# Feed-forward stage in pairs of batches, condition rows spread by TensorE, loads of x first, counts per batch in own banks

### Which function is being tuned?

```python
# layer 0: top-k mask of softmax(x) * side * cond, then a feed-forward of the 0/1 mask
adj = (side * cond) * softmax(x) / 16;  diagonal = -inf;  picked = top-2560 per batch
x = x + fp16(gelu(picked @ W0.T + bias0) @ W1.T + bias1)
# layer 1: causal 4-tap convolution with the condition rows, ternary weights, 8-bit activations
h = conv(x, cond) + b
x = x + bitlinear(gelu_tanh(bitlinear(h, w1)), w2)   # bitlinear: rows scaled to 127 and rounded, weights in {-1,0,1}
# layer 2: GRU over 256 steps, soft mixture of experts;  layer 3: block attention, layer norm, sparse experts
```

### Which lines change?

- First phase: the four loads of x are issued first; `cond` comes as one row, by ScalarE's queue, and two matmuls with ones spread it over the partitions; `side` is folded into the row scale, and GpSimd's eight `outer` products go. `maxima` of all batches run before the first score. The expert mixing (`eaw`, `mix`, `deltas`) and the index decoding move behind the search. Each batch's count above the threshold is summed in a bank of its own, so `pick(b)` waits for its own count alone; ScalarE takes square roots and tie copies by turns. The low part of w1 moves into the second phase, that of w0 is done in halves.
- Second phase: written out without a loop, for two batches at a time: 512 columns for each `widen` and `narrow` matmul, gelus of 512 columns, both gelus of layer 0 ahead of the tanh gelus. The first tap and the conversions to bf16 go to ScalarE; the rounding constant is taken off in ScalarE's copies out of PSUM, after fp32 transposes. Results go straight into `x2_tok`.
- Third phase: GpSimd builds each pair of one-hot rows just before its first use, in the first 32 steps.

```diff
-            sp.dma_start(eaw[:, :], A["eaw"]).then_inc(s_eaw, 16)
...
-            sp.dma_start(cond_rows[:, :, :], A["cond_rows"].partition_broadcast(P)).then_inc(s_rows, 16)
+            for b in range(B):
+                rows_in(b)
...
-            for i in range(NT):
-                pool.tensor_scalar(outer[:, i, :], cond_rows[:, i // 2, :], side[:, i:i + 1], 0.0, ALU.mult, ALU.add).then_inc(s_outer, 1)
+            act.dma_start(cond_row[:, :], A["cond_rows"].rearrange("b d -> (b d)").unsqueeze(0)).then_inc(s_cond, 16)
...
+            for h in range(2):
+                pe.matmul(bank[h][:, :], k.ones[0:1, :], cond_row[0:1, h * 512:(h + 1) * 512], start=True, stop=True).then_inc(s_wide, 1)
...
             def rank(b):
+                pe.wait_ge(s_norm, b + 1)
                 pe.wait_ge(s_above, b + 1)
+                pe.matmul(bank[4 + b][:, 0:1], k.ones[:, :], above[:, b:b + 1], start=True, stop=True).then_inc(s_above_n, 1)
...
-            low_part(1, w1, k.w1_parts)
+# phase_ffns, order on TensorE
+            widen(0, range(FC)); narrow(0, 0); narrow(0, 1)
+            widen(1, range(6)); to_tokens(0); to_tokens(1); widen(1, range(6, FC))
+            up(0); narrow(1, 0); up(1); narrow(1, 1)
+            down(0); down(1); to_channels(0); to_channels(1)
+            to_tokens(2); to_tokens(3); up(2); up(3)
+            down(2); to_channels(2); down(3); to_channels(3)
...
+# phase_ffns, order on VectorE (behind w1's low part, the ternary rounding, the index decoding)
+            residual(0); convolve(0); quantise_in(0); quantise_in(1)
+            quantise_hidden(0); quantise_hidden(1); residual(1); result(0); result(1)
+            convolve(1); quantise_in(2); quantise_in(3)
+            quantise_hidden(2); quantise_hidden(3); result(2); result(3)
...
+# phase_gru, GpSimd
+                if e == 0 and part == 0:
+                    for a, at in ((1, k.row_f), (0, k.col_f)):
+                        pool.tensor_scalar(k.hot[:, a, n, :], k.iota_f[:, :], at[:, n:n + 1], None, ALU.is_equal).then_inc(s["hot"], 1)
```

More of the change, by code:

```diff
@@ L328, in ties_out @@
                 act.activation(ties_row[:, :, b, :], bank[2 + b % 2][:, 0:KC * P].rearrange("p (j n) -> p j n", j=KC), ACT.Copy).then_inc(s_rowties_copied, 1)
+            act.wait_ge(s_ss, HALF)
+            for b in range(B):
+                act.activation(k.mu_inv[:, b * 512:(b + 1) * 512], bank[4 + b][:, :], ACT.Sqrt, scale=MSC ** -2).then_inc(s_norm, 1)
+                ties_out(b)
             act.wait_ge(s_babs, HALF)
[L331 to L336, removed]
+            act.activation(babs[:, :], k.bw[1][:, :], ACT.Abs, accum_out=bsum_col[:, 1:2]).then_inc(s_babs, 1)
             act.wait_ge(s_e3, 32)
@@ L377, in _ @@
                 t.then_inc(s_ss, 1)
[L379 to L382, removed]
             def row_ties(b):
@@ L418, in _ @@
             rank(1)
+            pe.wait_ge(s_norm, 3)
+            pe.wait_ge(s_eawp, 1)
+            pe.transpose(bank[6][0:ATOMS, 0:E3], eaw_p[:, :], k.ident[0:E3, 0:E3]).then_inc(s_mixT, 1)
             row_ties(3)
-            pe.wait_ge(s_above, B)
-            pe.wait_ge(s_rowties_copied, 3)
-            pe.matmul(bank[2][:, 0:B], k.ones[:, :], above[:, :], start=True, stop=True).then_inc(s_above_n, 1)
+            pe.wait_ge(s_mix, 1)
             rank(2)
             rank(3)
-            deltas(range(EARLY, NSC)).then_inc(s_delta, 1)
-            pe.wait_ge(s_norm, 4)
+            pe.wait_ge(s_e3, 32)
+            for s in range(NSC):
+                t = pe.matmul(DELTA[:, s * E3:(s + 1) * E3], atoms[:, s * P:(s + 1) * P], mix[:, :], start=True, stop=True)
+            t.then_inc(s_delta, 1)
+            pe.wait_ge(s_bsum_col, 1)
             pe.wait_ge(s_babs, HALF + 1)
-            pe.matmul(bank[6][:, 0:HALF + 1], k.ones[:, :], bsum[:, :], start=True, stop=True).then_inc(s_bsum, 1)
+            pe.matmul(bank[4][:, 8:10], k.ones[:, :], bsum_col[:, :], start=True, stop=True).then_inc(s_bsum, 1)
         @block.vector
@@ L461, in _ @@
             dve.tensor_scalar(eaw_s[:, 0:1], eaw_s[:, 2:3], -1.0, None, ALU.mult).then_inc(s_emax, 1)
[L462 to L476, removed]
+            for b in range(B):
+                maxima(b)
             scale_rows(0, 4)
             adjusted(0)
-            maxima(2)
             adjusted(1)
-            maxima(3)
             dve.wait_ge(s_diag, 1)
@@ L607, in phase_ffns @@
+        amax = sb("amax", [P, 2, B, 2])
+        qmul = sb("qmul", [P, 2, B, 2])
+        dequant = sb("dequant", [P, 2, B, 2])
+        rnd = sb("rnd", [P, 2, 2, D])
+        q_chan = sb("q_chan", [P, 2, 2 * KC, P], BF16)
+        hid1 = sb("hid1", [P, 2, 2, FF])
+        hq_chan = sb("hq_chan", [P, 2, 2, FC, P], BF16)
         s = {n: k.sem("ff_" + n) for n in
-             "l0a gelu0 l0b e16 x1 tern conv cv t1 x1tok q1 t2 q1t h hact q2 t3 q2t o x2 t4 x2t hot quant1 quant2 pad rnd x2copy".split()}
+             "l0_sum gelu0 setup e16 x1 tap cv conv t1x t1c x1tok rnd t2 q1 h hact rnd1 t3 q2 o x2 t4 ch tern tern16 chain".split()}
@@ L609, in phase_ffns, with pair, widen @@
         block = ctx.enter_context(nc.Block())
-        OUT_BANK = (6, 1)
-        def passes(eng, one):
-            one(0, True, False)
-            with eng.Fori(1, B - 1) as b:
-                one(b, False, False)
-            one(B - 1, False, True)
-        def batch(b):
-            return slice(b * S, (b + 1) * S) if type(b) is int else bass.ds(b * S, S)
+        def pair(t, c, hp):
+            return t[:, c, HP * hp:HP * hp + HP]
         @block.tensor
         def _(pe):
-            def widen(b, first):
-                if type(b) is not int or b >= 2:
-                    pe.wait_ge(s["q1t"], 2 * b - 2)
-                for f in range(FC):
-                    if not first or f >= 2:
-                        pe.wait_ge(s["gelu0"], FC * b + f - 1)
-                    n = 0
+            def widen(hp, fs):
+                for f in fs:
+                    n = FC * hp + f
+                    if n >= 2:
+                        pe.wait_ge(s["gelu0"], n - 1)
@@ L633, in widen @@
                     for c in range(KC):
                         for part in range(2):
-                            t = pe.matmul(bank[f % 2][:, 0:S], k.w0_parts[:, part, c, f * P:(f + 1) * P],
-                                          k.picked[:, c, batch(b)], start=(n == 0), stop=(n == 3))
-                            n += 1
-                    t.then_inc(s["l0a"], 1)
-            def narrow(b, c, first):
-                pe.wait_ge(s["gelu0"], FC * b + FC)
-                if not first:
-                    pe.wait_ge(s["e16"], KC * (b - 1) + c + 1)
+                            t = pe.matmul(bank[f % 2][:, :], k.w0_parts[:, part, c, f * P:(f + 1) * P], k.picked[:, c, hp * NTOK:(hp + 1) * NTOK],
+                                          start=(c == 0 and part == 0), stop=(c == KC - 1 and part == 1))
@@ L648, in narrow @@
                                       start=(f == 0 and part == 0), stop=(f == FC - 1 and part == 1))
-                t.then_inc(s["l0b"], 1)
-            def to_tokens(b, first):
-                if not first:
-                    pe.wait_ge(s["hact"], 2 * b)
-                for src, out, ready in ((x1_chan, bank[5], s["x1"]), (conv, bank[4], s["conv"])):
-                    pe.wait_ge(ready, KC * b + KC)
-                    off = 3 if src is x1_chan else 0
-                    for j in range(2):
-                        for c in range(KC):
-                            t = pe.transpose(out[:, j * D + c * P:j * D + (c + 1) * P], src[:, c, off + j * P:off + (j + 1) * P], k.ident[:, :])
-                    t.then_inc(s["t1"], 1)
@@ L663, in up @@
-            def up(b, last):
-                qv = bank[0][:, :].bitcast(BF16)
-                pe.wait_ge(s["tern"], 3)
-                for j in range(2):
-                    pe.wait_ge(s["q1"], 2 * b + j + 1)
-                    if j:
-                        pe.wait_ge(s["q1t"], 2 * b + j)
-                    elif last:
-                        pe.wait_ge(s["gelu0"], FC * B)
-                    for c in range(KC):
-                        t = pe.transpose(qv[:, c * P:(c + 1) * P], q_tok[:, j, c * P:(c + 1) * P], k.ident_bf[:, :])
-                    t.then_inc(s["t2"], 1)
-                    pe.wait_ge(s["q1t"], 2 * b + j + 1)
-                    if j:
-                        pe.wait_ge(s["hact"], 2 * b + j)
-                    else:
-                        pe.wait_ge(s["q1"], 2 * b + 2)
-                        pe.wait_ge(s["x1tok"], b + 1)
-                    for half in range(2):
-                        for c in range(KC):
-                            t = pe.matmul(bank[4 + half][:, :], q_chan[:, j, c, :], k.q1[:, c, half * 512:(half + 1) * 512], start=(c == 0), stop=(c == KC - 1))
-                    t.then_inc(s["h"], 1)
@@ L687, in down @@
-            def down(b, last=True):
-                hv = bank[7][:, :].bitcast(BF16)
-                pe.wait_ge(s["tern"], 6)
```

(241 more changed lines are left out.)

230 lines of the change are left out of this document (112 added, 118 removed).

### What does the profiler show before the change?

The page is one execution under the profiler, slowest core; times in us unless marked ns, Lnnn a source line. Parts: engine busy times, 40 slices in busy tenths (PEclk is TensorE's granted clock), DMA queues, the critical chain, the costliest instruction groups (busy, mean ns, idle before and its releaser), DMA issues. The chain is left out here.

```text
span 941.3 us, 32188 instructions
## 1 busy us (share of the span) xinstructions
PE 833.9 (89%) x13149; PEld 613.5 (65%) x13149; DVE 561.3 (60%) x2124; ACT 397.3 (42%) x1699; POOL 225.0 (24%) x413
## 2 busy tenths in 40 slices
PE   3678778639999999999999999985699998988998
PEld 2566556428787778878788788863266575665754
DVE  6999887645565544444444444447565657565587
ACT  3777556343333333333333333334436354544321
POOL 3000393003222366623222232236200000000100
PEclk9999799675555555555555555555799999999999
DMA  8500000000000000000000000003000000000000
GB/s 259 214 0 1 1 0 1 1 12 3 3 3 3 4 3 3 3 4 3 3 3 3 3 3 3 4 2 129 1 1 1 2 1 1 1 2 1 2 23 23
DMA packets 10584, 17.26 MB, mean 18 GB/s; under 512 B 2984, under 2 KB 8344, under 8 KB 10008
## 3 DMA queue, kind: packets, MB, share of 16 engines
q1 hardware_dynamic: 10456, 15.44, 5.0%
HBM read 14.39 MB, written 1.05 MB: 16 GB/s over the span
## 5 line engine op out<-in xcount | busy, mean ns | idle before, releaser
L1050 PEld LDWEIGHTS psum<-parts,w_hh_parts 128*128 128x128 f16 x8192 | 240.3, 104 | 89.0 <-DVE parts L1191 88.8
L1050 PE MATMUL psum<-parts,w_hh_parts 128*128 128x4 f16 (+1 forms) x8192 | 260.3, 168 | 3.5 <-DVE parts L1191 3.1
L963 POOL TENSOR_SCALAR values<-hot,gated_parts 128x256 f16<-128x256 f16 x256 | 122.3, 478 | 272.3 <-DVE parts L1195 248.8
L1095 PE MATMUL psum<-values,hot 128*128 128x256 f16 x512 | 169.7, 435 | 0.0
L1120 ACT ACTIVATE r_gate<-psum 128x8 f32<-128x8 f32 x256 | 46.3, 181 | 238.9 <-PE psum L1050 238.9
L1188 DVE TENSOR_TENSOR_SCAN n_in<-r_gate,psum 128x24 f32<-128x24 f32 x256 | 52.0, 203 | 134.4 <-ACT r_gate L1120 134.3
L1191 DVE TENSOR_TENSOR_SCAN parts<-k_gate,steps 128x24 f16<-128x24 f32 x256 | 53.2, 208 | 82.4 <-ACT steps L1127 82.4
L1020 PE MATMUL psum<-x_parts,w_ih_parts 128*128 128x64 f16 x576 | 90.1, 321 | 0.0
L1095 PEld LDWEIGHTS psum<-values,hot 128*128 128x128 f16 x512 | 75.5, 181 | 0.0
L1412 POOL TENSOR_TENSOR x_chan<-mu_lo,x_chan 128x256 f16<-128x256 f32 x8 | 5.1, 668 | 251.4 <-ACT x_chan L1811 251.4
L365 PE MATMUL psum<-hit,ones_bf 128*128 128x64 bf16 x1024 | 48.7, 198 | 18.2 <-DVE hit L495 18.2
(11 more groups left out here) (342 smaller groups left out, 1328.9 us busy)
## 6 DMA issues: line engine op xcount, KB each, us to landing
w<-in_w_dram SPq DMA_DIRECT2D x2, 1024.0 KB, 10.9
mu_unit<-in_mu_dram SPq DMA_DIRECT2D x1, 2048.0 KB, 14.7
bw<-in_bw_dram SPq DMA_DIRECT2D x2, 1024.0 KB, 18.1
moe_w<-in_moe_w_dram SPq DMA_DIRECT2D x2, 1024.0 KB, 6.1
x_tok<-in_x_dram SPq DMA_DIRECT2D x4, 256.0 KB, 4.8
x_chan<-in_x_chan_dram SPq DMA_DIRECT2D x1, 1024.0 KB, 8.7
out_dram<-junk SPq DMA_DIRECT2D x8, 128.0 KB, 1.7
w_ih<-in_w_ih_dram SPq DMA_DIRECT2D x1, 768.0 KB, 7.0
```

The costliest lines, as they stand in the source:

```text
L963: pool.tensor_scalar(values[:, pair % RING, part, :], k.hot[:, 1, n, :], gated_parts[:, part, n, e:e + 1], 0.0, ALU.mult, ALU.add).then_in ...
L1050: return pe.matmul(out, w, state, start=False, stop=last, skip_group_check=True)
L1095: p = pe.matmul(bank[4 + c][:, 0:D], k.hot[:, 0, n, c * P:(c + 1) * P], values[:, pair % RING, part, :], start=(n == 0 and part == 0), sto ...
```

### What were the times without the change?

| what | before |
|---|---|
| time, median of three | 943.0 us (941.91 to 944.06) |
| profiled execution: time / span | 943.25 us / 941.3 us |
| first search mask (end of score forming) | 18.62 us |
| search, up to the last counts | about 18.6 to 93 us |
| ties, ranks, last weight split, up to the barrier | 93 to 109.0 us |
| feed-forward phase | 110.2 to 206.9 us |
| 100 us from 110: busy PE / DVE / ACT / POOL | 69.6 / 69.1 / 51.2 / 41.0 us, granted clock 0.80 |
| GRU phase, mixture of experts and the rest | 207 to 941 us |
| GpSimd, 16 one-hot rows (line 788, `row_f`) | 16.66 us |
| GpSimd, one `values` tile (line 963, x256) | 478 ns mean |

### What did the forecast say?

No engine is full where the change acts; chains of short steps handing over between engines set the time. Sum: 943 - 4.5 (start) - 4 (ties and ranks) - 18.5 (feed-forward) + 1 (GRU) = 917 us, range 907 to 927.

### Did it help?

Change in run time: -1.5%.

The change makes the kernel faster: 928.73 us (927.84 to 930.48) against 943.21 us, a ratio of 0.985 (95% interval 0.9831 to 0.9869), or 14.5 us: 1.5 per cent, where 917 us would have been 2.8. It lies 1.7 us above the predicted range of 907 to 927. The profiled execution of after has a span of 926.1 us, 15.2 less than before.

What follows compares the result with a forecast made beforehand.

Steps and rivals of the forecast that it cites:

- direction: Whole kernel: faster, 917 us from 943; chances faster 0.95, same 0.02, slower 0.03.
- the place of the main gain: Feed-forward phase: the largest saving, 18 to 19 us, expected from running two batches in pairs.
- Start: First phase up to the first search mask: mask at about 14 us instead of 18.62, 4.5 us saved.
- Ties and ranks: End of the first phase: w1 split, joint counts and early mixing leave, ranks start sooner; about 4 us saved.
- The weight split that left the end: Last step before the first phase's barrier: the 2.27 us split of w1 leaves, costing little beside the first widening matmuls.
- the expert products: End of the first phase: with the ternary weights' scale they end it, about 4 us earlier; no separate cost given.
- Feed-forward: Second phase, batches in pairs: about 78 us instead of 96.7 by the new order with old durations; 18 to 19 saved.
- The sign and the mechanism: Feed-forward phase: gets shorter, as paired batches share handovers, with fewer table loads and rounding passes; 18 to 19 us.
- Fewer table switches and dropped passes: Feed-forward phase: 1.28 us table loads fall to two, VectorE loses a rounding pass per tensor; no separate saving given.
- GpSimd no longer works beside VectorE: Feed-forward phase: GpSimd's work beside VectorE goes, as part of the 18 to 19 us saved; no separate size.
- GRU: First 32 GRU steps: GpSimd has room for the 32 one-hot rows beside its 478 ns tiles; about 1 us lost.
- The rival that the prediction named: First GRU steps: one-hot rows delay them by 33 us, pairs save only a few, time near 950; slower given 0.03.

### Why the time fell by 14.5 us and not by 26

The main cause of the gain is that two batches go through layer 1 of the feed-forward phase together, so that one batch's steps fill the other's handovers. With every instruction kept and only this overlap taken out, the phase grew from 86.0 to 95.7 us, where it took 97.0 before the change, and the kernel from 928.7 to 937.9, where it took 943.2. The overlap works in the second half of the phase: there the order without it cost 9.2 us, in the first half 0.5. The 9.2 include what TensorE's lower clock in that half cost (0.55 for 19 us, 0.80 behind), which was not separated. What the wider instructions and the work moved to ScalarE are worth by themselves was not measured.

The prediction was right on the direction and on the place of the main gain. Its steps:

- *Start: 4.5 us saved by loading x first and dropping GpSimd's outer products.* Right: the first search mask came at 14.19 us instead of 18.62, 4.43 earlier. The first scores formed 1.43 us earlier, and the rest of the gain lies in the later batches, whose maxima no longer stand between the scores.
- *Ties and ranks: 4 us saved.* Too much; at most 1.9 were, and behind the search 0.7 to 1.7 over six profiles with the new first phase. The weight split that left the end gave about 2.4 us, as forecast. But the ranks ended only 0.9 us sooner, and the expert products, which the step put at the end without a price, took 1.6 us more there: 3.73 us for all 32 behind the ranks, where 18 took 2.17.
- *Feed-forward: 18.5 us saved, from following the new order through with the old durations.* This is the step that failed most. The sign and the mechanism hold; the size is 11.0, because the phase took 86.0 us and not 78. The single steps of that reckoning are not on record, so what it left out is read from the runs.
- One part is a wait in TensorE's queue. The narrow products of the second pair (layer 0's second matmuls) stand there ahead of the second batch's `up` and of the first `down` (the two matmul steps of layer 1): ScalarE waits 3.99 us for the transposes behind the first of them, and the first `down` starts 7 us after its input is ready. With the first of these products issued a few instructions earlier, and the same work, the first half of the phase was 3.6 us shorter in the execution that was traced; about 1.5 of them are matmuls that ran at full clock instead of half.
- Another part is that the old durations did not hold. The granted clock was 0.52 for 13 us of the second half, behind a wait of 2.88 us of TensorE, and eight matmuls took 3.74 us, where four took 1.04 at full clock in the kernel before. This cost about 2.4 us, an estimate: 24.6 instead of 27.0 us for that half in the one execution in which the clock recovered soon. With a full clock held by matmuls put into TensorE's waits, the half took 25.85.
- How much of the missing 7.5 us the two parts explain stays open. In the traced execution with the product moved forward the phase was 6.0 us shorter, but that was the fastest of four, and by the medians the kernel gained 2.1 us, not clear of noise.
- *Fewer table switches and dropped passes.* Both help, by part of their length. Without any later switch the old kernel's phase became 2.1 us shorter, of the 6.4 that five switches last. Putting the dropped rounding passes back cost 3.5 us of the 7.4 that they keep VectorE busy.
- *GpSimd no longer works beside VectorE.* Its share in the old phase was not measured by itself. In the new phase, building the rows there adds only 0.7 us.
- *GRU: 1 us given back, because GpSimd has room for the one-hot rows.* Mis-sized: the scans take 4.6 us longer, and the preparation 0.4. GpSimd has the room; the price is paid by VectorE, on the chain of the steps: 20 of its instructions with two SBUF inputs slow from about 0.2 us to 0.3 to 0.53 where GpSimd starts an instruction just ahead of them. With the rows moved back into the feed-forward phase the scans took 418.56 us, as before the change. The rival that the prediction named, rows that hold up the first GRU steps by a full 33 us, did not come.

The measured parts are 4.4 + 1.9 + 11.0 - 5.0 = 12.3 us of the 15.2 between the two spans; the remaining 2.9 lie in the last stage, which has the same program; its time ran from 302.2 to 303.7 us in two profiles with the old phases and from 300.9 to 302.5 in six with the new ones, and no run shows an effect of the change there.

### What carries over to other kernels?

When a pair of independent pieces is to fill each other's waits, write down the order of each engine's queue and ask what stands ahead of the piece that the others wait for; here one product moved a few instructions earlier took 3.6 us out of the traced execution. A tail with no other work to fill it can lose twice, by its own waits and by TensorE's clock: with the overlap taken out, the second half grew by 9.2 us and half of it ran at a granted clock of 0.55. Work moved into an engine's idle time is free only if it does not slow the engine that carries the chain: look at the durations of the chain's instructions, not only at the gaps. And compare the clock of the execution that was profiled with that of the others before a stage time is taken as the kernel's.

### What did the runs show of the hardware?

- VectorE's instructions with both inputs in SBUF slow down beside GpSimd, the one that reads PSUM does not: 0.40 and 0.53 us against 0.21 and 0.18 for the two state scans, and 204 ns at most for the scan with a PSUM input in 256 steps. The Trainium skill says so in "SBUF — State Buffer", section "Who interferes with whom": a VectorE instruction with two SBUF inputs contends with a GpSimd instruction that reads SBUF. The trace agrees. It also shows when: in the 30 steps with one-hot rows the 20 slowed ones all start within 0.25 us of the start of a GpSimd instruction, and a scan that starts 0.71 us into a GpSimd instruction of 0.93 us takes its usual 0.21.
- After waits of the same length, 2.88 us, TensorE's half clock lasted some 13 us in one kernel and 3 us in another, with the same instructions behind the wait. Executions of one kernel differ as well: of four with the narrow product moved forward, one took 923.4 us at a granted clock of 0.744 over the span, and three took 926.35 to 928.4 at 0.734 to 0.736. A higher clock need not pay: with matmuls put into TensorE's waits all four executions had 0.743 to 0.746, and at 928.45 us the kernel was no faster than without them.
